# q, k and v of the self-attention as plain fp32 products instead of three products of high and low halves

**Trace summary.** How to read it: one execution, slowest core, us unless ns; L and a number is a source line. 1 busy time by engine, 2 the same in 40 slices (tenths; PEclk the granted TensorE clock), 3 DMA queues, 4 the chain that set the end, 5 groups by cost and what they waited for, 6 DMA issues and landing times.

```text
span 247.4 us, 8771 instructions
## 1 busy us (share of the span) xinstructions
PE 239.6 (97%) x3746; PEld 215.7 (87%) x3746; DVE 174.6 (71%) x440; ACT 91.3 (37%) x211; POOL 73.9 (30%) x133
## 2 busy tenths in 40 slices
PE   8899999999999999999999999999999999999994
PEld 7899989899889988999889989999889986987662
DVE  2255784875498746987489747977579748958885
ACT  2235540563036512472037503472046403432320
POOL 3100054360218301470118201560128101822442
PEclk9999999999999999999999999999999999999998
DMA  6969941897040221404040221404000000000001
GB/s 185 391 237 364 337 181 13 269 402 286 9 173 5 49 124 15 183 3 173 3 173 21 85 91 36 161 1 173 3 3 25 3 0 3 25 3 0 21 3 42
DMA packets 9941, 26.42 MB, mean 107 GB/s; under 512 B 1168, under 2 KB 6576, under 8 KB 7856
## 3 DMA queue, kind: packets, MB, share of 16 engines
q1 hardware_dynamic: 9904, 25.87, 29.8%
HBM read 24.82 MB, written 1.05 MB: 105 GB/s over the span
## 4 chain that ended last, share of the span: by engine, by line
PE 86%; DVE 7%; DMA 2%; issue 2%; POOL 1%; SPq 1%; ACT 0%; DVEq 0%; POOLq 0%
PE ps_x L558 11%; PE pair1a L544 6%; PE pair1a L426 6%; PE pair1b L544 6%; PE ps_s L459 6%; PE pair0b L391 4%; PE pair0a L391 4%; PE pair0a L518 4%; PE ps_z L426 3%; PE pair1b L518 3%; PE pair0b L518 3%; PE pair0a L426 3%; PE ps_z L367 2%; PE ps_x L518 2%; DMA x_all<-in_x 2%; PE ps_y L683 2%
## 5 line engine op out<-in xcount | busy, mean ns | idle before, releaser
L558 PE MATMUL ps_x<-wo,att 128*128 128x256 f32 x128 | 29.2, 381 | 0.0
L558 PEld LDWEIGHTS ps_x<-wo,att 128*128 128x128 f32 x128 | 23.7, 190 | 3.3 <-issue 0.4
L1497 POOL TENSOR_TENSOR b_var<-b_mv,ln_eps 128x1 f32<-128x1 f32 x7 | 1.3, 190 | 71.7 <-DVE b_mv L1142 71.7
L846 ACT ACTIVATE lin_t<-pair1a 128x256 f32<-128x256 f32 x8 | 3.1, 384 | 46.3 <-PE pair1a L367 46.3
L1138 DVE TENSOR_TENSOR x<-ps_x,x_bo 128x256 f32<-128x256 f32 x8 | 3.4, 424 | 22.6 <-PE ps_x L558 22.6
L518 PE MATMUL pair0b<-prob_t,keys 64*128 64x128 f32 x128 | 17.8, 279 | 0.0
L426 PE MATMUL pair1a<-q_sb,wk 64*128 64x128 f32 x128 | 17.7, 278 | 0.0
L426 PE MATMUL pair1b<-q_sb,wk 64*128 64x128 f32 x128 | 17.7, 278 | 0.0
L518 PE MATMUL pair0a<-prob_t,keys 64*128 64x128 f32 x128 | 17.4, 276 | 0.1
L459 PE MATMUL ps_s<-qt,keys_t 128*32 128x64 f32 x960 | 17.1, 228 | 0.0
L426 PEld LDWEIGHTS pair1a<-q_sb,wk 64*128 64x128 f32 x128 | 15.5, 188 | 1.1 <-issue 0.3
(11 more groups left out here) (262 smaller groups left out, 718.2 us busy)
## 6 DMA issues: line engine op xcount, KB each, us to landing
keys_t<-in_ctx_t SPq DMA_DIRECT2D x8, 1028.0 KB, 7.0
keys<-in_ctx_k SPq DMA_DIRECT2D x8, 1024.0 KB
wq<-in_wq SPq DMA_DIRECT2D x2, 512.0 KB, 5.0
wk<-in_wk_t SPq DMA_DIRECT2D x2, 512.0 KB, 7.0
wv<-in_wv SPq DMA_DIRECT2D x1, 1024.0 KB, 5.2
wo<-in_wo SPq DMA_DIRECT2D x1, 1024.0 KB, 9.2
out<-x SPq DMA_DIRECT2D x8, 128.0 KB, 1.7
sw_raw<-in_swqkv_t SPq DMA_DIRECT2D x1, 768.0 KB, 6.5
```

The source lines that it names most:

```text
L558: last = mm(ps_x[:, 0:D], att[:, c, :], wo[:, c, :], start=(c == 0), stop=(c == HP - 1))
L846: return nc.scalar.activation(o, i, ACT.Copy)
L1497: g.tensor_tensor(mean, src, eps[:, 0:n], ALU.add).then_inc(s[mean_s], 1)
```

**Old kernel.**

| what | value |
| --- | --- |
| median time, 3 runs | 249.08 us (248.66 to 249.62) |
| profiled execution: its time, its span | 249.43 us, 247.4 us |
| TensorE (PE) busy | 239.6 us (97%) |
| its weight loads (PEld) | 215.7 us (87%) |
| VectorE (DVE) busy | 174.6 us (71%) |
| ScalarE (ACT) busy | 91.3 us (37%) |
| GpSimd (POOL) busy | 73.9 us (30%) |
| mean granted TensorE clock | 0.996 |
| chain that ended last: PE, DVE | 86%, 7% |

**Task.**

```python
x = x + _L0_xattn_ref(_layernorm(x), ctx_1024, Wq, Wkv, Wout, bout)
x = x + _L0_attn_ref(_layernorm(x), Wqkv, bqkv, gq, gk, Wout, bout, gout)
x = x + _L0_ffn_ref(_layernorm(x), packed_weight, weight_scale, bias)

def _L0_attn_ref(x, Wqkv, bqkv, gq, gk, Wout, bout, gout):
    qkv = x @ Wqkv.T + bqkv
    q, k, v = jnp.split(qkv, 3, axis=-1)
    q = rmsnorm(q, gq)
    k = rmsnorm(k, gk)
    ...
```

**Change tried.** q, k and v of tiles 0 to 6 become plain fp32 products of one transposed row `b_xn_t` with `sw_raw`, one for each half of the inputs. The high and low halves of rows and weights go, with the instructions that made them and the semaphores that guarded them. `b_xn_t_set`, which ScalarE's copy sets, takes the place of `b_xn_lo_set`, which VectorE's subtraction set. Eight idle products of 128 columns (`keep_clock`) are added ahead of the transposition of the second tile's row.

```diff
--- before.py
+++ after.py
@@ -110,7 +110,6 @@
         wv = sb("wv", [P, KD, INNER])
         wo = sb("wo", [P, HP, D])
         bo = sb("bo", [P, D])
-        sw_hi, sw_lo = sb("sw_hi", [P, KD, 3 * D], F32R), sb("sw_lo", [P, KD, 3 * D], F32R)
         sbias = sb("sbias", [P, 3 * D])
         rope_a = sb("rope_a", [P, 2 * D])
         rope_b = sb("rope_b", [P, 2 * D])
@@ -165,7 +164,7 @@
         b_var = sb("b_var", [P, 1])
         b_rstd = sb("b_rstd", [P, 1])
         b_xn = sb("b_xn", [P, D])
-        b_xn_hi, b_xn_lo = sb("b_xn_hi", [P, KD, P], F32R), sb("b_xn_lo", [P, KD, P], F32R)
+        b_xn_t = sb("b_xn_t", [P, KD, P])
         qk = sb("qk", [P, 2 * D])
         v = sb("v", [P, KD, KVW])
         junk = sb("junk", [P, D])
@@ -256,12 +255,12 @@
                 engine.wait_ge(s["qt_by_dve"], JOBS * t + n - 2)
 
         names = """idle_set x0_in x12_in x_in ident_in const_in wq0_in wq1_in wk0_in wk1_in wv_in wo_in bo_in self_in out_in sw_in ffn_in
-            keys_t0_in keys_t1_in keys0_in keys1_in half_set pads_set sw_hi_set sw_lo_set ident16_set rope_set gout_set codes_set fw_set
+            keys_t0_in keys_t1_in keys0_in keys1_in half_set pads_set ident16_set rope_set gout_set codes_set fw_set
             ln_stats_set ln_mv_set ln_var_set ln_rstd_set xn_set xn_t_filled xn_t_set q_filled q_set qt_a_filled qt_b_filled
             qt_by_act qt_by_dve sc9_filled sc9_set sc_filled masked_set sc_keys_set sc_t_filled sc_set max_set off_set
             exp_set sum_set inv_set prob_set prob9_set prob_w_set prob_t_filled prob_t_set prob9_t_set mix_a_filled
             mix_b_filled mix_by_act mix_by_dve att_filled att_by_act att_by_dve o_filled x_bo_set x1_set b_stats_set
-            b_mv_set b_var_set b_rstd_set b_xn_set b_xn_t_filled b_xn_hi_set b_xn_lo_set qk_filled v_filled qk_set v_set sq_set
+            b_mv_set b_var_set b_rstd_set b_xn_set b_xn_t_filled b_xn_t_set qk_filled v_filled qk_set v_set sq_set
             sq_mean_set sq_rinv_set r_a_set r_b_set roped_set feat_set feat_t_filled qf_t_set kv_filled state_set num_filled den_set
             den_inv_set lin_set lin_t_filled lin_t_set y_filled y_set y_sq_set y_mean_set y_rinv_set y_g_set x2_set x2_b_set
             f_stats_set f_mv_set f_var_set f_rstd_set f_xn_set amax_set act_scale_set dq_set dq_w_set f_q_set f_r_set f_i_set
@@ -352,12 +351,6 @@
         def _(pe):
             mm = nc.tensor.matmul
 
-            def product(o, left, right, start, stop):
-
-                mm(o, left[0], right[0], start=start, stop=False)
-                mm(o, left[0], right[1], start=False, stop=False)
-                return mm(o, left[1], right[0], start=False, stop=stop)
-
             def keep_clock(n, bank, cols=2 * P):
                 for _ in range(n):
                     mm(bank[:, 0:cols], idle[:, 0:P], idle[:, P:P + cols], start=True, stop=True)
@@ -374,7 +367,7 @@
                 if t == 2:
                     pe.wait_ge(s["sc9_set"], 1)
                 if t >= 3:
-                    pe.wait_ge(s["b_xn_lo_set"], t - 2)
+                    pe.wait_ge(s["b_xn_t_set"], t - 2)
                 transpose(ps_z, xn).then_inc(s["xn_t_filled"], 1)
 
             def q_half(t, j, chunks=range(4)):
@@ -415,7 +408,7 @@
                     if t == 0:
                         pe.wait_ge(s["wk1_in"], 16)
                     if t >= 2:
-                        pe.wait_ge(s["b_xn_lo_set"], t - 1)
+                        pe.wait_ge(s["b_xn_t_set"], t - 1)
                         pe.wait_ge(s["qk_set"], t - 1)
                 else:
                     wait_qt(pe, t, j - 2)
@@ -500,7 +493,7 @@
                     if t + 1 < TILES:
                         wait_qt(pe, t + 1, 3)
                     else:
-                        pe.wait_ge(s["b_xn_lo_set"], t)
+                        pe.wait_ge(s["b_xn_t_set"], t)
                         pe.wait_ge(s["qk_set"], t)
                 elif j == 2:
                     if t + 1 < TILES:
@@ -570,23 +563,21 @@
                 transpose(ps_z, b_xn).then_inc(s["b_xn_t_filled"], 1)
 
             def back_qk(u):
-                pe.wait_ge(s["b_xn_lo_set"], u + 1)
+                pe.wait_ge(s["b_xn_t_set"], u + 1)
                 pe.wait_ge(s["x1_set"], u + 1)
                 if u == TILES - 2:
                     pe.wait_ge(s["sc_keys_set"], TILES)
                 if u == 0:
-                    pe.wait_ge(s["sw_lo_set"], KD)
+                    pe.wait_ge(s["sw_in"], 16)
                 for k in range(KD):
-                    last = product(ps_x[:, 0:2 * D], (b_xn_hi[:, k, :], b_xn_lo[:, k, :]),
-                                   (sw_hi[:, k, 0:2 * D], sw_lo[:, k, 0:2 * D]), k == 0, k == KD - 1)
+                    last = mm(ps_x[:, 0:2 * D], b_xn_t[:, k, :], sw_raw[:, k, 0:2 * D], start=(k == 0), stop=(k == KD - 1))
                 last.then_inc(s["qk_filled"], 1)
 
             def back_v(u):
                 if u >= 1:
                     pe.wait_ge(s["y_set"], u)
                 for k in range(KD):
-                    last = product(ps_y[:, 0:D], (b_xn_hi[:, k, :], b_xn_lo[:, k, :]),
-                                   (sw_hi[:, k, 2 * D:3 * D], sw_lo[:, k, 2 * D:3 * D]), k == 0, k == KD - 1)
+                    last = mm(ps_y[:, 0:D], b_xn_t[:, k, :], sw_raw[:, k, 2 * D:3 * D], start=(k == 0), stop=(k == KD - 1))
                 last.then_inc(s["v_filled"], 1)
 
             def last_std_row(u):
@@ -828,6 +819,7 @@
             keep_clock(5, ps_x)
             q_half(0, 0)
             q_half(0, 1)
+            keep_clock(8, ps_x, 128)
             transpose_xn(1)
             for j in range(JOBS):
                 qt_job(0, j)
@@ -892,7 +884,7 @@
 
             def back_xn(u):
                 act.wait_ge(s["b_xn_t_filled"], u + 1)
-                copy(b_xn_hi[:, :, :], ps_z[:, 0:D]).then_inc(s["b_xn_hi_set"], 1)
+                copy(b_xn_t[:, :, :], ps_z[:, 0:D]).then_inc(s["b_xn_t_set"], 1)
 
             def back_squares(u):
                 act.wait_ge(s["qk_set"], u + 1)
@@ -990,10 +982,6 @@
                     drain_mix(t, j)
                 if u >= 0 and not front:
                     back_qf(u)
-                if t == 0:
-                    act.wait_ge(s["sw_in"], 16)
-                    for k in range(KD):
-                        copy(sw_hi[:, k, :], sw_raw[:, k, :]).then_inc(s["sw_hi_set"], 1)
                 drain_values(t)
                 if u >= 0 and front:
                     back_qf(u)
@@ -1151,12 +1139,6 @@
                 dve.wait_ge(s["b_mv_set"], t + 1)
                 V.tensor_scalar(b_xn[:, :], x1[:, t % 2, :], b_mv[:, 0:1], None, ALU.subtract).then_inc(s["b_xn_set"], 1)
 
-            def b_xn_low(u):
-                dve.wait_ge(s["b_xn_hi_set"], u + 1)
-                V.tensor_tensor(b_xn_lo[:, :, :].rearrange("p k n -> p (k n)"), ps_z[:, 0:D],
-                                b_xn_hi[:, :, :].rearrange("p k n -> p (k n)").bitcast(F32), ALU.subtract)\
-                    .then_inc(s["b_xn_lo_set"], 1)
-
             def back_bias_qk(u):
                 dve.wait_ge(s["qk_filled"], u + 1)
                 if u >= 1:
@@ -1337,12 +1319,6 @@
                 V.scalar_tensor_tensor(x3[:, u % 2, :], ffn_bank(u)[:, 0:D], dq_w[:, u % 2:u % 2 + 1], x2_b[:, u % 2, :], ALU.mult, ALU.add)\
                     .then_inc(s["x3_set"], 1)
 
-            def wqkv_low():
-                dve.wait_ge(s["sw_hi_set"], KD)
-                for k in range(KD):
-                    V.tensor_tensor(sw_lo[:, k, :], sw_raw[:, k, :], sw_hi[:, k, :].bitcast(F32), ALU.subtract)\
-                        .then_inc(s["sw_lo_set"], 1)
-
             def prepare_ffn():
                 V.tensor_copy(ident16[:, :], ident).then_inc(s["ident16_set"], 1)
                 dve.wait_ge(s["ffn_in"], 48)
@@ -1360,8 +1336,6 @@
                 take_scores(t)
                 if 1 <= t < TILES - 2:
                     front_norm(t + 2)
-                if u >= 0:
-                    b_xn_low(u)
                 softmax_off(t)
                 if t == 2:
                     dve.wait_ge(s["out_in"], 48)
@@ -1395,7 +1369,6 @@
                 if t == 0:
                     dve.wait_ge(s["x_in"], 16)
                     front_moments(range(3, TILES))
-                    wqkv_low()
                 if u >= 0:
                     back_state(u)
                 if w >= 0:
```

**Predicted.** The prediction took TensorE, busy for 97% of the span, to bound the kernel. It summed 249.1 + 3.4 (products) - 0.4 (last subtraction) + 0.1 (idle products) to about 252.1 us and said 252.0 us, range 250.5 to 253.2.

**Outcome.** The edit cost 1.1% of the run time.

The changed kernel takes 252.32 us (median of 6 runs, 251.08 to 253.1) against 249.17 us before (6 runs, 248.66 to 250.67). The recorded ratio of the runs is 1.0106, 95% interval 1.0078 to 1.0135: slower by 1.06%, or 2.6 us (1.9 to 3.4 us). The two medians lie 3.15 us apart, inside that interval. The profiled execution of the changed kernel was the slowest of its six, 253.1 us, with a span of 250.9 us; its trace is read for where time went, and the sum is taken from the timed runs.

What follows compares the result with a forecast made beforehand.

Steps and rivals of the forecast that it cites:

- 0.48 us more for each tile, 3.4 us for seven: q, k and v products of seven tiles on TensorE: plain fp32 takes 2.64 us a tile against 2.16 us.
- The terms of that 0.48 us: Per tile on TensorE: q and k 1.44 us before, 1.76 us after; v 0.72 us before, 0.88 us after.
- The last step's subtraction is on the chain and goes, so about 0.4 us: Last step, VectorE: its 0.34 us subtraction is on the chain of waits; removing it gives back about 0.4 us.
- The subtractions of the other tiles should return next to nothing: VectorE's subtractions for the other tiles lie beside a busy TensorE, so removing them saves next to nothing.
- 0 to 0.2 us for the idle products: Start: eight added idle products fall in TensorE's 0.7 us wait for the second normalised row, costing 0 to 0.2 us.
- VectorE's stream sets more starts than the waits show: Rival: VectorE's hidden stream matters; seven subtractions (2.4 us) and the weights' return, ending near 249.3 us; within 0.5%: 10%.

**Why the prediction was right.**

The prediction, 252.0 us with a range of 250.5 to 253.2, held: the change took 252.32 us, and the kernel before with only the products changed took 252.97 us. The main cause of the loss is TensorE's own stream. In a kernel where TensorE runs almost without a pause, six single-pass products of 512 columns took 1.39 to 1.47 us and four plain fp32 passes 1.72 us, and for v 0.76 us became 0.92 us. With only the products changed, and nothing taken off the other engines, the kernel was slower by 1.34% (interval 0.99 to 1.70%), 3.3 us of 249.4; with only VectorE's subtractions taken off and three single-pass products kept, it took 0.14% less (0.35% less to 0.07% more).

- "0.48 us more for each tile, 3.4 us for seven": the price of a tile is right, the number of tiles that pay it is not. In the fourth and fifth step, a step being the time between the starts of neighbouring output products, 27.34 us with three single-pass products and no subtractions became 27.81 us with plain ones: 0.47 us. But in the first step only 0.22 us showed (25.91 to 26.13 us) and in the last nothing (23.23 to 23.24 us). With three products TensorE waits for the softmax in both, about 0.26 us in the first and 0.3 us in the last, and the longer products fill that wait. Over the seven steps the two traces differ by 2.3 us, or 2.5 us without a pause of 0.22 us in the third step of the kernel with three products.
- The terms of that 0.48 us were close, and their errors cancel. q and k measured 1.39 us (without the wait for the low half) and 1.72 us, where 1.44 and 1.76 us had been estimated; v measured 0.76 and 0.92 us, where 0.72 and 0.88 us had been. The differences, 0.33 and 0.16 us, are those estimated, 0.32 and 0.16 us.
- The Trainium skill, page "FP8 and Floating Point Precision", section "TensorE Precision Notes", counts a true fp32 product as four passes through the array. The traces show two records of 0.43 us for a plain product of 512 columns and one of 0.23 us for a single-pass one, 3.7 times as long, so they agree in size. By four against three the q and k products would have gone from 1.39 us to an estimated 1.85 us; the measured 1.72 us decides.
- "The last step's subtraction is on the chain and goes, so about 0.4 us": with plain products and the subtractions kept, the last step is 0.29 us longer than in the change, which is of the right kind and somewhat smaller. With three products kept, taking the subtraction away returned only 0.04 us, because TensorE then waited for the softmax.
- "The subtractions of the other tiles should return next to nothing": they returned 0.03 to 0.07 us in the fourth and fifth step. The wait was missed because the prediction looked at TensorE's matmuls, which had waited 0.2 us in all, and not at its weight loads, which had waited 1.4 us in five steps for the low half: 0.62 us in the last and 0.19 us in each of four others, of which 0.06 us reached the chain.
- "0 to 0.2 us for the idle products": without them the changed kernel took 251.97 us, against 252.32 us with them; the ratios to before differ by 0.0010, less than either is uncertain. In the trace of the change TensorE still waited 0.3 us for the row behind them.
- "VectorE's stream sets more starts than the waits show": this way of ending not slower falls. With its seven subtractions and those of the weights gone and the products' number and kind unchanged, the kernel took 0.35 us less (0.14%) and not 2.4 us or more.

What the prediction did not have is the end. From the last tile's output product to the end of the span, the three kernels without VectorE's subtractions (the change, the change without the idle products, and the one with three products kept) took 25.62 to 25.69 us, and the two with them (the kernel before, and the one with only the products changed) 25.30 and 25.33 us. It takes back about what the last step gives.

The steps of the change's trace add up to 1.54 us more than before, and the end to 0.39 us more. The trace of before had pauses that the change's had not: sixteen q products that take 1.79 us in other steps took 2.16 us in the third and 2.07 us in the sixth, 0.65 us together. The sum of the three is 2.6 us, the size of the timed difference; that these pauses are absent from most executions of before was not tested.

That the predicted sum, 3.1 us more than before (its terms as written make 252.2 us, where it says 252.1), came so near is in part luck. Its term for the products was about 0.9 us too large (3.4 us against the 2.5 us of the traces), and the 0.4 us that the end adds was not in it.

**What to carry to other kernels.**

Where one engine streams without a pause, price a change by that engine's time alone, read from the starts of neighbouring instructions at the clock of that stretch; work taken off an engine beside it returns only where a row of the chain, or a wait of the weight loads, shows it, and only as far as the next wait allows (0.04 us of a subtraction of 0.34 us in the last step here). Three single-pass fp32r products took about a fifth less of TensorE's time here than one plain fp32 product (1.39 against 1.72 us for q and k of a tile), and the subtractions that they need were nearly free because they lay beside it: without them the kernel took 0.14% less (0.35% less to 0.07% more). A single trace can hold pauses of a microsecond that the timed runs average out; compare steps in the middle of the kernel before believing a difference in one stretch.

**What the runs showed that was not expected.**

In all three kernels without VectorE's subtractions (the change, with and without its idle products, and the one with three products kept), VectorE stood still for 0.40 us ahead of the last tile's residual sum with nothing that the profile shows to wait for. From the chain of the change:

```profile
225.21 3.67 PE ps_x L551 x16
228.88 0.03 issue
228.91 0.02 DVEq L1125
228.93 0.40 issue
229.32 0.43 DVE x L1126
```

and of the kernel with only the products changed, where the subtractions are there:

```profile
223.87 3.67 PE ps_x L556 x16
227.53 0.03 issue
227.56 0.02 DVEq L1135
227.58 0.04 issue
227.63 0.44 DVE x L1136
```

The gap is 0.40 us in one and 0.04 us in the other, at the same instruction. What the three kernels with the long gap have in common is that the subtractions are missing ahead of it on VectorE. How that leads to a gap was not tested and stays open, as does the cause of TensorE's gaps of 0.24 to 0.96 us.
